# A main stream worked in parts of 128 tokens, and experts' waits by chunk

### What is the reference?

```python
x = L0(x, ctx, masks)  # self-attention, cross-attention, relu feed-forward; layernorm after each
x = L1(x, ctx)         # causal attention, cross-attention, feed-forward; key lengths from zero energies
x = L2(x, ctx, ctx)    # linear attention: encoder layer on 2*ctx, decoder layer on x
x = L3(x, ctx)         # layernorm, attention, layernorm, cross-attention, then the experts:
#   h = ln(x); vals, idx = top_k(h @ rw.T + rb, 2); gates = softmax(vals)
#   h1 = gelu(h @ fc1[e].T + b1[e]); eo[e] = h1 @ fc2[e].T + b2[e]     (8 experts, 512 wide)
#   return x + sum of the two chosen eo[e] * gate
```

### What does the change do?

Transpositions, output products and down products of the main stream put the first 128 tokens into the wide bank and the second 128 into a bank SA. ScalarE copies each part by itself, and the next product, the statistics and the normalisation take the parts from the two banks. The output product onto X is measured by VectorE straight from the banks, and ScalarE copies it to X in two parts after the statistics. Experts wait for the hidden layer chunk by chunk, the gates' transposition and the experts' bias get banks SA of their own, the last expert's halves lie in two banks, and the store is two transfers. The first expert's projection stands ahead of the logits. Useless products become fewer. ORDER is another permutation of the same steps, in the attentions too.

```diff
-KEEP_WARM = {"turn": 10, "out_product": 2, "up": 2, "down": 2, "lin_kv": 2, "lin_out": 2, "out_turn": 2, "logits": 2}
+KEEP_WARM = {"turn": 8, "up": 2, "lin_kv": 2, "lin_out": 2, "out_turn": 2}
...
 ORDER
-... o5t o5 n14s n14 h3 r g mix0 mix1 gt bias mix2 mix3 mix4 mix5 mix6 mix7 mix8 store
+... o5t o5 n14s n14 h3 mix0 r g mix1 gt mix2 bias mix3 mix4 mix5 mix6 mix7 mix8 store
...
+        def half_banks(st):
+            if st.s:
+                return [W[st.w % 2]] * TT
+            return [W[st.w % 2], SA[1 + st.base.get("first_half", 0) % 2]]
...
 # TensorE
+                def half_done(st, t, ins):
+                    if t:
+                        ins.then_inc(wide_full, 1)
+                    elif st.s == 0:
+                        ins.then_inc(sem["first_half"], 1)
+                def turned_half(st, t):
+                    pe.wait_ge(sem["turned"], st.own["turned"] - TT + t + 1)
...
                 def queries(st):
-                    pe.wait_ge(sem["turned"], st.own["turned"])
-                    pe.matmul(wide(st.w)[:, 0:T], weights(st.weight), XT[0][:, :], start=True, stop=True) \
-                      .then_inc(wide_full, 1)
+                    bank, w = wide(st.w), weights(st.weight)
+                    for t in range(TT):
+                        turned_half(st, t)
+                        last = pe.matmul(bank[:, half_slice(t)], w, XT[0][:, half_slice(t)], start=True, stop=True)
+                    last.then_inc(wide_full, 1)
...
                 def out_product(st):
-                    bank = wide(st.w)
-                    add_x(bank)
-                    pe.wait_ge(sem["turned"], st.own["turned"])
-                    for t in range(TT):
-                        last = pe.matmul(bank[:, t * 128:(t + 1) * 128], OF[0][:, t * 128:(t + 1) * 128],
-                                         weights(st.wo), start=False, stop=True, skip_group_check=True)
-                    last.then_inc(wide_full, 1)
+                    banks = halves(st)
+                    add_x(banks)
+                    for t in range(TT):
+                        turned_half(st, t)
+                        half_done(st, t, pe.matmul(banks[t][:, half_slice(t)], OF[0][:, half_slice(t)],
+                                                   weights(st.wo), start=False, stop=True, skip_group_check=True))
...
                 def expert(st):
                     if e >= 1:
-                        pe.wait_ge(sem["prob"], st.own["prob"])
                         bank = wide(w)
                     for c in range(CHUNKS):
...
                         if e >= 1:
-                            for i in range(c * TT, (c + 1) * TT):
-                                t, d = i // CHUNKS, i % CHUNKS
+                            pe.wait_ge(sem["prob"], by[f"mix{e - 1}"].base["prob"] + c + 1)
+                            for t in range(TT):
...
 # ScalarE
                 def turn(st):
-                    w = wide(st.w)
...
+                    for half, w in halves(st):
+                        if st.g:
+                            act.activation(dst[:, half], w[:, half], ACT.Identity, bias=col(st.g[1]),
+                                           scale=col(st.g[0])).then_inc(sem["turned"], turned_by(st))
...
                 def out_product(st):
-                    w = wide(st.w)
+                    act.wait_ge(wide_full, st.w + 1)
+                    act.wait_ge(sem["variance"], st.base["variance"] + 1)
                     if st.own.get("affined", 0):
                         act.wait_ge(sem["affined"], st.own["affined"])
-                    act.activation(X[:, :, :].rearrange("p t d -> p (t d)"), w[:, 0:TT * D], ACT.Copy) \
-                       .then_inc(sem["residual"], 1)
+                    for t, bank in enumerate(half_banks(st)):
+                        ins = act.activation(X[:, t, :], bank[:, half_slice(t)], ACT.Copy)
+                    ins.then_inc(sem["residual"], 1)
...
 # VectorE
                 def stats(st):
-                    own(st, "residual", "summed")
+                    if st.src != "PSUM":
+                        own(st, "residual", "summed")
                     for t in range(TT):
-                        dve.bn_stats(BN[s][:, t, 0:6], src[:, t, :]).then_inc(dve_chain, 1)
+                        if st.src == "PSUM":
+                            wait_half(by[st.of], t)
+                        dve.bn_stats(BN[s][:, t, 0:6], src[t]).then_inc(dve_chain, 1)
```

More of the change, by code:

```diff
@@ L120 @@
 PART_OF = {name: i for i, part in enumerate(MATS) for name, _ in part}
+HALVED = ("turn", "out_turn", "out_product", "down")
 def uses(kind, p):
     if kind == "turn":
-        return {"turned": 1}, [("turned", 1)]
+        return {"turned": TT}, [("turned", TT)]
     if kind == "stats":
@@ L457, in program_steps @@
     for e in range(EXPERTS + 1):
[L458 to L461, removed]
+        add("expert", f"mix{e}", [f"mix{e - 1}", "g"] + ["bias"] * (e >= 3) if e else ["h3"], e=e)
+        if e == 2:
+            add("gates_turn", "gt", ["g"])
+            add("expert_bias", "bias", ["gt", "mix2"])
     add("store", "store", [f"mix{EXPERTS}"])
@@ L505 @@
[L505 to L509, removed]
@@ new lines @@
+ff0u ff0 n2s n2 x1 f2 m0 a2q a2ql a2k a2l a2qs0 a2ks0 a2ks1 a2qs1 a2m0/0 a2m0/1 a2m0/2 a2w a2m0/3 a2s0 a2m1/0 a2m1/1
+a2m1/2 a2z a2m1/3 a2n0 a2m2/0 a2m2/1 a2e0/0 a2e0/1 a2m2/2 a2m2/3 a2e0/2 a2m3/0 a2m3/1 a2s1 a2n1 a2e0/3 a2s2 a2m3/2
+a2e1/0 a2n2 a2v0 a2m3/3 a2s3 a2e1/1 a2r0 a2e1/2 a2e1/3 a2n3 lek a2v1 a2e2/0 a2e2/1 a2e2/2 a2e2/3 a2r1 a2e3/0 a2e3/1
+a2e3/2 a2v2 a2e3/3 a2r2 a2v3 a2r3 z0 n3s lekv n3 leq y1 nz m1 a3q a3ql a3x a3l a3qs0 f3 a3ks0 leo a3m0/0 a3m0/1
+a3qs1 a3m0/2 a3ks1 let a3y a3m0/3 le a3m1/0 a3s0 a3m1/1 p6 a3m1/2 n6s a3m1/3 a3n0 a3e0/0 a3m2/0 a3m2/1 n6 a3e0/1
@@ L518 @@
+mix1 gt mix2 bias mix3 mix4 mix5 mix6 mix7 mix8 store
 """.split()
@@ L535, in plan @@
         n, wide = uses(kind, p)
+        if s == 0 and kind in HALVED:
+            n["first_half"] = 1
         assert not wide or all(len(released) + len(wide) <= w + WIDE_BANKS for w in open_banks.values()), name
@@ L852, in weights, with halves @@
                     return mat(name)
+                def halves(st):
+                    wide(st.w)
+                    if st.s == 0 and st.base.get("stile"):
+                        pe.wait_ge(sem["stile"], st.base["stile"])
+                    return half_banks(st)
+                def half_done(st, t, ins):
[5 more added lines that the diff above has]
+                    pe.wait_ge(sem["turned"], st.own["turned"] - TT + t + 1)
                 def keep_warm(st):
@@ L886, in turn @@
                             pe.wait_ge(sem["summed"], st.own["summed"] - TT + t + 1)
-                        last = pe.transpose(w[:, t * 128:(t + 1) * 128], src[:, t, :], identf[:, :])
-                    last.then_inc(wide_full, 1)
+                        half_done(st, t, pe.transpose(banks[t][:, half_slice(t)], src[:, t, :], identf[:, :]))
                 def masks(st):
@@ L1115, in out_turn, with add_x @@
                     pe.wait_ge(sem[st.of], st.own[st.of])
-                    bank = wide(st.w)
+                    banks = halves(st)
                     for t in range(TT):
-                        last = pe.transpose(bank[:, t * 128:(t + 1) * 128], OT[st.s][:, t, :], identf[:, :])
-                    last.then_inc(wide_full, 1)
-                def add_x(bank):
+                        half_done(st, t, pe.transpose(banks[t][:, half_slice(t)], OT[st.s][:, t, :], identf[:, :]))
+                def add_x(banks):
                     for t in range(TT):
-                        pe.matmul(bank[:, t * 128:(t + 1) * 128], identf[:, :], X[:, t, :], start=(t == 0), stop=False,
+                        pe.matmul(banks[t][:, half_slice(t)], identf[:, :], X[:, t, :], start=True, stop=False,
                                   skip_group_check=True)
@@ L1129, in out_product @@
                     if not st.acc:
-                        pe.wait_ge(sem["turned"], st.own["turned"])
-                        times(st.w, OF[st.s], weights(st.wo))
+                        banks = halves(st)
+                        for t in range(TT):
+                            turned_half(st, t)
+                            half_done(st, t, pe.matmul(banks[t][:, half_slice(t)], OF[st.s][:, half_slice(t)],
+                                                       weights(st.wo), start=True, stop=True))
                         return
@@ L1135, in out_product, with chunk @@
                             pe.wait_ge(sem[name], st.own[name])
-                    bank = wide(st.w)
-                    add_x(bank)
-                    pe.wait_ge(sem["turned"], st.own["turned"])
+                    banks = halves(st)
+                    add_x(banks)
                     for t in range(TT):
-                        last = pe.matmul(bank[:, t * 128:(t + 1) * 128], OF[0][:, t * 128:(t + 1) * 128],
```

(104 more changed lines are left out.)

89 lines of the change are left out of this document (45 added, 44 removed).

### Where does the old version spend its time?

One profiled execution on the slowest core, in us unless ns is written; L12 is line 12 of the kernel. 1 busy time (PEld: TensorE's weight loads), 2 busy tenths in 40 slices (PEclk: granted clock), 3 DMA queues, 4 the chain that ended last, 5 costly groups with the idle time before them and its releaser, 6 DMA issues. The chain is left out here.

```text
span 291.9 us, 5226 instructions; the slowest of 8 cores (288.3 to 291.9 us)
## 1 busy us (share of the span) xinstructions
PE 246.6 (84%) x1805; PEld 153.9 (53%) x1805; DVE 165.9 (57%) x583; ACT 122.7 (42%) x254; POOL 48.8 (17%) x123
## 2 busy tenths in 40 slices
PE   5789987898988997668978887878987799889995
PEld 2446444554645774344534544436633464478885
DVE  6698267963336946789564465448733882341111
ACT  6426723564423553224713221134752169254441
POOL 7811020400320110202004220210101010000000
PEclk9979999999997999999999999959999789999999
DMA  6140693400002400040010000003200100000000
GB/s 153 40 120 1 207 317 110 148 1 0 11 18 51 151 3 0 16 159 1 4 26 2 0 0 3 0 18 81 102 1 2 27 1 3 1 2 0 0 2 18
DMA packets 10209, 13.15 MB, mean 45 GB/s; under 512 B 1104, under 2 KB 7368, under 8 KB 10056
## 3 DMA queue, kind: packets, MB, share of 16 engines
q1 hardware_dynamic: 10040, 12.79, 14.9%
q10 hardware_dynamic: 144, 0.04, 0.1%
HBM read 10.27 MB, written 0.13 MB: 36 GB/s over the span
## 5 line engine op out<-in xcount | busy, mean ns | idle before, releaser
L1377 ACT ACTIVATE P<-ST 128x512 f32<-128x512 f32 (+1 forms) x96 | 51.6, 583 | 24.5 <-PE ST L1063 14.7
L862 PE MATMUL SA<-max_pick,identb 128*128 128x512 bf16 x154 | 38.6, 379 | 0.0
L1843 DVE TENSOR_REDUCE NEG<-SA 128x2 f32<-128x512 f32 x48 | 29.4, 681 | 0.8 <-PE SA L1017 0.8
L1515 POOL TENSOR_TENSOR RS<-MV,minus_half 128x2 f32<-128x2 f32 x15 | 10.6, 706 | 99.0 <-DVE MV L1665 99.0
L1100 PE MATMUL W<-P,V 128*32 128x256 f32 (+1 forms) x384 | 24.9, 376 | 1.5 <-ACT P L1377 1.1
L1839 DVE CUSTOM_DVE_ANT_0 HB<-SA,mask_q 128x256 f32<-128x256 f32 x64 | 22.7, 420 | 0.9 <-PE SA L1017 0.5
L1017 PE MATMUL SA<-PK,PQ 128*128 128x256 bf16 (+1 forms) x96 | 17.0, 281 | 6.2 <-DVE NEG L1843 3.0
L1355 ACT ACTIVATE PQ<-W,ones_row 64x512 bf16<-64x512 f32 x20 | 13.6, 682 | 20.1 <-PE W L961 19.9
L1443 ACT ACTIVATE HB<-ST,COL 128x256 f32<-128x256 f32 x32 | 15.1, 475 | 16.1 <-PE ST L1256 16.1
L1848 DVE COPY OG<-W 128x256 f32<-128x256 f32 x24 | 10.2, 425 | 20.2 <-PE W L1100 20.2
L862 PEld LDWEIGHTS SA<-max_pick,identb 128*128 128x128 bf16 x154 | 15.1, 98 | 11.6
(11 more groups left out here) (259 smaller groups left out, 435.7 us busy)
## 6 DMA issues: line engine op xcount, KB each, us to landing
EXPERT<-in_expert_mats SPq DMA_DIRECT2D x8, 512.0 KB, 4.8
ROW<-in_rows SPq DMA_DIRECT2D x1, 1796.0 KB
SQ<-Q SPq DMA_DIRECT2D x36, 32.0 KB
MAT<-in_mats SPq DMA_DIRECT2D x2, 512.0 KB, 11.9
MAT<-in_mats SPq DMA_DIRECT2D x1, 768.0 KB, 12.8
MAT<-in_mats SPq DMA_DIRECT2D x1, 704.0 KB, 4.9
SK<-K SPq DMA_DIRECT2D x18, 32.0 KB
MAT<-in_mats SPq DMA_DIRECT2D x1, 516.0 KB, 13.8
```

Source lines behind the costliest of these rows:

```text
L862: pe.matmul(SA[0][:, :], identb[:, :], max_pick[:, :, :].rearrange("p j c -> p (j c)"), start=True, stop=True)
L1377: act.activation(P[:, *probs(st.g, st.k, 0, used)], ST[n % EXP_BANKS][:, 0:used], ACT.Exp, scale=ATTN_SCALE).then_inc(sem["prob"], 1)
L1843: ins = dve.tensor_reduce(dst, tile, AX.X, ALU.max)
```

### What were the times without the change?

| what | value |
|---|---|
| time, median of 3 runs | 292.81 us (292.63 to 293.21) |
| profiled execution (its own time) | 293.79 us |
| its span, slowest core | 291.9 us (cores 288.3 to 291.9) |
| TensorE products busy | 246.6 us, 84% |
| VectorE busy | 165.9 us, 57% |
| ScalarE busy | 122.7 us, 42% |
| GpSimd busy | 48.8 us, 17% |
| mean granted TensorE clock, by core | 0.965 to 0.987 |

### What was predicted before the run?

Bound by a nearly always busy TensorE in the experts' stage and one chain through the engines between attentions: 292.8 - 5.0 (experts) - 4.4 (borders) - 0.8 (statistics) + 1.5 (clock) = 284.1 us, range 279.5 to 289.5.

### Faster or slower?

Run time went down by 3.2%.

| what | before | after |
|---|---|---|
| time, median | 293.01 us | 283.53 us (283.19 to 284.75) |
| ratio | | 0.9684, 95% interval 0.9651 to 0.9717 |
| profiled execution (its own time) | 293.79 us | 284.75 us |
| its span, slowest core | 291.9 us | 283.0 us |
| TensorE products, busy | 246.6 us | 238.0 us |

The kernel is 9.5 us faster. The two profiled executions differ by 9.0 us.

A forecast was written before the change was run, and what follows sets the result against it.

The forecast's parts named there:

- The experts: Experts' stage: shorter waits for GELUs, an earlier start, the bias' bank and an overlapping last half give 5.0 us in sum.
- The wait for all four GELUs: Borders of the experts: waiting chunk by chunk removes about 0.4 us at each of eight, 3.0 us together.
- the start: Before the first expert: logits fill the 1.78 us GELU wait and the second projection starts on the first chunk, 1.2 us less.
- the bias and the last expert's halves: Experts' stage: the bias no longer waits for a turn's bank and the last half overlaps, 0.8 us.
- The borders between the attentions: Main stream between attentions: 0.4 us at each of eleven borders, 4.4 us, plus 0.8 us for statistics at the X products.
- statistics straight from the banks: The two X products: statistics read straight from the bank give 0.4 us each, 0.8 us.
- the 0.4 us for all the others: Eleven borders: statistics under the second product (0.25 us) and halved transpositions and copies (0.2 us twice), taken as 0.4 us each.
- Two copies: Halved copies at the borders: two fixed costs on ScalarE, set against the estimated gain of 0.2 us twice.
- The warming products: Between attentions: a pair stands on the main stream's chain for 0.43 us; fewer of them count against the gain, 1.5 us.
- one more loss of clock: With fewer warming products: one more loss like the 3.3 us from 175 to 212 us, weighed at 1.5 us.
- The order of steps: Inside the attentions: the new order counted as nothing, either way.
- The way to the other side: Without warming pairs the clock falls at four more borders, 13.2 us against 10.2 us gained: 295.8 us; chance of slower 0.09.

### Why was the prediction right, and which of its steps were not?

The forecast was 284.1 us and the time 283.5 us. That they lie so close is partly luck: errors of both signs met in the sum.

The main cause: two parts of about the same weight. On two cores of the same mean clock, 9.1 us apart, the experts' stage gave 4.3 us (36.79 to 32.49 us), as TensorE's waits in it are gone, and everything ahead of it 4.8 us, most of it between the attentions, where two banks let the halves overlap and fewer warming products stand on the path. With the waits for all GELUs alone put back the kernel took 286.6 us, 3.1 us more than the 283.5 us of the change, 2.4 us of it in the stage. With one bank and the old warming products both put back it took 290.6 us, 7.0 us more. These 7.0 us are not a share of the 9.5 us: one bank with the new order is slower in places than the kernel before ever was (the second linear attention with its norm took 10.84 us against 10.38 us, the first cross-attention 28.6 against 28.1 us), and one bank with the old order was not run. So how the 4.8 us divide into halves, warming products, clock and reading straight from the bank is only partly shown.

The experts, forecast at 5.0 us, gave 4.3 us. The wait for all four GELUs was priced at 0.4 us at each of eight borders, 3.0 us together. Eight times 0.4 us is 3.2 us, and one of the eight waits, ahead of the first expert's second layer, is priced again as the start. From the first product of one expert to that of the next it took 3.92 us (279.14 to 283.06 us in the chain of waits), and takes 3.52 us now. Four borders show these 0.40 us plainly, 1.6 us; seven alike would be 2.8 us, but at one of the seven the bias now stands between the experts and no wait shows. With only this wait put back into the change the stage grew by 2.4 us, 0.4 us of it at the start; with only the waits by chunk put into the kernel before, the stage shrank by 3.3 us, from 36.79 to 33.50 us, the start included, while the whole kernel fell by 1.1 to 2.8 us. The start was priced at 1.2 us: from the end of the copy into XT to the first second-layer product it took 3.77 us and takes 2.72 us now, 1.05 us less. For the bias and the last expert's halves 0.8 us was forecast; if the borders are taken at 2.0 to 2.8 us, 0.45 to 1.25 us are left over for them, and no run changed them alone. The mechanism was right; the term of the waits was too large, and the others were about right.

The borders between the attentions, forecast at 5.2 us (0.4 us at each of eleven and 0.8 us for statistics straight from the banks), gave 3.5 us on the two cores, in the nine of them that can be cut out; the other two lie inside the causal attention and the cross-attention behind it, which got shorter by 1.0 us, norms included. The X products' two borders fell from 5.07 to 4.27 us each, 0.8 us, as forecast. The term that was mis-sized is the 0.4 us for all the others: the two feed-forwards gave 1.35 us together, the borders after the first two attentions 0.24 us (the first of them differs by up to 1.0 us from core to core), the linear attentions and the last feed-forward 0.29 us. Two copies cost ScalarE more than one, as the prediction allowed for: 0.37 and 0.36 us in place of 0.47 us. But the small gain of the linear attentions is a loss of clock: the first of them took 12.30 us at 1.00 before, 12.59 us at 0.86 on this core now, and 11.79 us on the one core of the change that kept 1.00 there.

The warming products are the step that was mis-sized most. The prediction named a pair of 0.43 us on the path but had no term for taking it away, and weighed one more loss of clock at 1.5 us. One more loss did come: in the first linear attention the clock fell on seven of the eight cores of the profiled execution, which cost 0.6 to 0.9 us there, and on two of eight in the trace of the kernel with only the waits for all GELUs put back. Over the span the mean clock was nevertheless 0.981 in the change and 0.979 in the kernel before, as other stretches lost less, the last attention above all. And the removal itself paid more than it cost. With only the old warming products put back the kernel took 285.7 us, 2.2 us more, although the clock rose to 0.985 and the first linear attention kept 1.00 on all eight cores.

What the prediction didn't see is that the two banks and the warming products depend on each other. With the parts put back into one bank and the fewer warming products kept, the kernel took 290.2 us and the clock was 0.970: TensorE then stood idle for 1.41 us in the last border, against 0.61 us with two banks. With the old warming products added to that the pause was 0.81 us, the clock 0.979 again and the time 290.6 us. So fewer products lost 0.009 of the clock in one bank and 0.004 in two; in one bank that ate up what they saved, in two it did not. That the pauses are the cause of the lower clock is inferred: ahead of the first linear attention TensorE paused for 1.23 us with fewer products and for 0.50 us with the old number, where no core lost the clock. But one core of the change had the same 1.23 us and kept it, and no run changed a pause alone.

The Trainium skill, "TensorE: Matmul & The Clock Gate", Part 1, says that the throttled clock is the default and that activity releases it. The traces agree in part: with fewer warming products and the new order the first linear attention ran at 0.86 or 0.87 on two to seven of eight cores in three traces, and with the old number at 1.00 on all eight in four; in the last attention more products did not help in two banks (1.00 on two cores with them, on five without).

The order of steps was counted as nothing, and in the sum that was right: with the old order up to the experts the change took 283.3 us. This is in part a cancellation, as the old order kept the clock in the first linear attention and took longer in the causal attention. The attentions got shorter by 1.3 us in the traces, 1.0 us of it in the last one, and most of that is the clock: it took 25.17 us at a mean clock of 0.93 in the kernel before and 24.14 us at 1.00 in the change, but 24.34 us on a core of the kernel before that had 1.00.

The way to the other side, four more losses of clock and 295.8 us, did not come.

### What carries over to other kernels?

Where one engine waits for a batch of another's results, look whether its first instruction needs only the first of them: waiting piece by piece cost no work here and gave 3.3 us in a stage of 36.8 us. Splitting a serial chain into halves, done here with a bank for each half, pays where the consumer waits for the producer's whole result. Products that only keep TensorE's clock up should be counted anew whenever the pauses change: the same removal brought nothing clear with one bank and 2.2 us with two. And two cores of the same mean clock should be compared stretch by stretch, as a loss in one place can hide a gain in another.

### What did the runs show of the hardware that was not expected?

The same instructions take one of a few lengths by the clock that was granted. In the change, the last attention took 24.13 to 24.15 us on the five cores with a clock of 1.00 in it, and 25.49 to 25.50 us on the three with 0.93, so the loss of clock cost 1.36 us or nothing, within one execution. Which cores have the lower mean clock differs from execution to execution, and the slowest core sets the time.

A loss of clock costs by the place where it falls. In the cross-attention of the second block, where VectorE is busy for 27 of 36 us, a clock of 0.95 in place of 1.00 cost 0.7 to 0.9 us (35.21 against 35.93 to 36.14 us in the change); in the last attention a clock of 0.93 cost 1.36 us, and in the first linear attention 0.86 or 0.87 cost 0.6 to 0.9 us (11.79 against 12.37 to 12.69 us).
